# Softmax two heads at a time, and the last chunk's final stages sequence by sequence

## What was changed

For blocks 1 and 2 the mask addition scales by the negative and takes the minimum, so the negated maximum comes out of it and the separate negation goes; the four heads are handed on in two groups of two, from the maximum to the turning on TensorE. The second products of the experts are issued as two steps with a semaphore each; in chunks 0 to 2 those of one tile now stand in the list behind half of the first products of the next. For the last chunk everything behind the attention (output product, experts, norm, last product, store) is done for one sequence of 256 tokens and then for the other, and the experts' weights are loaded twice for it. A number of places from unit 90 on are other numbers.

```diff
 
 PLACE = {
     "up": [20.361, 37.774, 53.282, 69.2, 84.763, 103.509, 123.675, 150.322],
-    "up end": [35.49, 52.243, 66.359, 84.262, 100.699, 123.811, 147.706, 164.324],
+    "up end": [35.49, 52.243, 66.359, 84.262, 100.699, 123.295, 147.706, 164.324],
     "m norm": [17.582, 33.706, 50.292, 66.056, 81.912, 97.369, 120.398, 147.186],
-    "m final": [19.93, 35.985, 51.948, 68.347, 84.357, 99.748, 122.714, 149.431],
-    "a norm": [3.377, 20.163, 36.916, 52.263, 68.917, 84.488, 101.558, 116.342, 131.609, 150.183, 166.089],
-    "a final": [7.866, 22.012, 40.506, 55.564, 72.704, 88.512, 104.539, 119.432, 135.547, 153.576, 168.822],
+    "m final": [19.93, 35.985, 51.948, 68.347, 84.357, 99.748, 122.714, 149.477],
+    "a norm": [3.377, 20.163, 36.916, 52.263, 68.917, 84.488, 101.558, 116.342, 131.609, 150.183, 165.05],
+    "a final": [7.866, 22.012, 40.506, 55.564, 72.704, 88.512, 104.539, 119.432, 134.701, 153.576, 168.822],
     "trig": [3.589, 20.401, 35.517],
-    "out": [17.616, 33.486, 49.425, 65.605, 81.749, 97.151, 113.474, 129.833, 145.534, 161.861, 177.973, 194.882],
-    "first": [137.43, 168.366, 179.31, 201.305],
-    "z norm": [141.577, 174.923, 183.457, 207.201],
-    "z final": [144.398, 176.596, 185.493, 212.617],
-    "last": [145.545, 178.406, 187.993, 221.687],
+    "out": [17.616, 33.486, 49.425, 65.605, 81.749, 97.151, 113.474, 129.833, 145.534, 161.755, 177.973, 191.6,
+        194.901],
+    "first": [137.43, 169.55, 179.31, 193.854, 198],
+    "z norm": [141.577, 174.923, 183.064, 198.2, 202.6],
+    "z final": [144.398, 176.596, 185.493, 201.6, 205.384],
+    "last": [145.545, 178.406, 187.993, 204.573, 209.491],
     "q0 first": [-0.458, 2.946],
     "k0 first": [-0.054, 2.321, 1.654, 3.267],
     "q0": [-0.46, 1.879, 2.452],
     "q2": [0.073, 1.078],
     "k2": [-0.167, 0.282, 4.809, 2.078, 2.91],
     "v2": [1.691],
-    "out 2": [-0.229, -0.152, 0.28, 0.9],
-    "experts": [0.314, 0.533, 1.113, 0.998],
-    "z stats": [-0.298, 0.784, 0.756, 1.406, 2.27],
-    "z parts": [0.874, 2.977, 1.615, 0.743],
-    "last step": [0.67],
+    "out 2": [-0.233, -0.229, 0.066, 0.655],
+    "experts": [0.513, 0.533, 1.635, 1.133, 0.603],
+    "experts of one": [0.1, 0.5, 0.9, 0.875, 0.856],
+    "z parts of one": [0.057, 0.541, -0.395, -0.359],
+    "z stats of one": [-0.631, 1.464, 1.458, 1.5, 2.246],
+    "z stats": [-0.298, 0.784, 0.657, 1.406, 2.27],
+    "z parts": [0.874, 2.977, 2.496, 0.743],
+    "last step": [0.67, 1.463],
     "a stats": [0.101, 1.202, 1.481, 1.791, 2.6],
     "m stats": [-0.005, 1.086, 0.904, 1.25, 1.935],
     "down": [0.802],
...
 
 
+BOTH = 2
+
+
+def sequences(h):
+    return (0, 1) if h == BOTH else (h,)
+
+
+def parts_of(n):
+
+    return (0, 1) if (2, n) == ORDER[-1] else (BOTH,)
+
+
+def span(h):
+
+    return slice(0, 512) if h == BOTH else slice(256 * h, 256 * h + 256)
+
+
+def tokens(i):
+
+    return (0, 4) if i[0] != "z" or i[1] == BOTH else (2 * i[1], 2 * i[1] + 2)
+
+
+def norm_span(i):
+    return span(i[1]) if i[0] == "z" else span(BOTH)
...
     def down(self, q, c, m):
         self.banked("down", q, c, m)
 
-    def first(self, n, t, m):
+    def first(self, n, t, m, h):
         us = [self.dp.take() for _ in range(2)]
-        self.add("first", n, t, m, us)
+        self.add("first", n, t, m, h, us)
         self.dp.give(*us)
 
-    def second(self, n, t):
-        self.banked("second", n, t)
-
-    def last(self, n, m):
-        self.banked("last", n, m)
+    def second(self, n, t, h):
+        u = self.dp.take()
+        self.add("second", n, t, h, 0, u)
+        yield
+        self.add("second", n, t, h, 1, u)
+        self.dp.give(u)
...
             for m in range(4):
                 self.at(x + r * c + PLACE["down"][0] + m * r / 4, self.down, q, c, m)
 
-    def tail(self, n):
-
-        x = PLACE["out"][ITEM[2, n]]
+    def tail(self, n, h):
+
+        part = n + (h == 1)
+        x = PLACE["out"][ITEM[2, n] + (h == 1)]
         for m in range(4):
-            self.at(x + PLACE["out 2"][m], self.out, 2, n, m)
-        x = PLACE["first"][n]
+            self.at(x + PLACE["out 2"][m], self.out, 2, n, m, h)
+        x = PLACE["first"][part]
+        a, b, c, d, step = PLACE["experts" if h == BOTH else "experts of one"]
         for t in range(4):
-            a, b, c, step = PLACE["experts"]
-            self.at(x + step * t + a, self.first, n, t, 0)
-            self.at(x + step * t + b, self.first, n, t, 1)
-            self.at(x + step * t + c, self.second, n, t)
-        i = ("z", 0, n)
-        x, y = PLACE["z norm"][n], PLACE["z final"][n]
-        self.over(self.stats(i), [x + z for z in PLACE["z stats"]])
-        self.over(self.final(i), [y + z for z in PLACE["z parts"]])
+            self.at(x + step * t + a, self.first, n, t, 0, h)
+            self.at(x + step * t + b, self.first, n, t, 1, h)
+            self.over(self.second(n, t, h), [x + step * t + c, x + step * t + d])
+        i = ("z", h, n)
+        x, y = PLACE["z norm"][part], PLACE["z final"][part]
+        self.over(self.stats(i), [x + z for z in PLACE["z stats" if h == BOTH else "z stats of one"]])
+        self.over(self.final(i), [y + z for z in PLACE["z parts" if h == BOTH else "z parts of one"]])
         for m in range(4):
-            self.at(PLACE["last"][n] + PLACE["last step"][0] * m, self.last, n, m)
+            self.at(PLACE["last"][part] + PLACE["last step"][0 if h == BOTH else 1] * m, self.last, n, m, h)
 
...
                     nh = HEADS[layer(g)]
                     per = 4 // nh
                     s = ssr.buf(ss_of[g])
-                    e.wait_ge(*g_norm.of(g))
                     for k, u in enumerate(us):
                         bank = dp.buf(u)
                         e.wait_ge(*dp.over(u))
                         for x in range(per):
                             for hh in range(nh):
+                                e.wait_ge(*g_norm.of(g, hh // 2))
                                 r = e.transpose(bank[:, 128 * (nh * x + hh):128 * (nh * x + hh) + 128],
                                                 s[:, hh, 128 * (per * k + x):128 * (per * k + x) + 128], ident[:, :])
                         r.then_inc(*p_tr.up(g, k))
                                              p[:, nh * kt + hh, :], start=(kt == 0), stop=(kt == kts - 1))
                     r.then_inc(*p_va.up(g))
                 elif kind == "out":
-                    L, n, m, u = a
+                    L, n, m, h, u = a
+                    sp = span(h)
                     w = piece(n, "o", L, m)
                     e.wait_ge(*ready(n, "o", L, m))
-                    e.wait_ge(*d_cx.of(16 * ITEM[L, n] + 14))
+                    e.wait_ge(*d_cx.of(16 * ITEM[L, n] + (12 if h == 0 else 14)))
                     e.wait_ge(*dp.over(u))
-                    product(dp.buf(u)[:, :], [(part(w, 128 * c, 128 * c + 128), (CX[:, 0, c, :], CX[:, 1, c, :]))
-                                              for c in range(4)]).then_inc(*p_out.up(L, n, m))
-                    uses(p_out, (L, n, m), n, ("o", L, m))
+                    product(dp.buf(u)[:, sp], [(part(w, 128 * c, 128 * c + 128), (CX[:, 0, c, sp], CX[:, 1, c, sp]))
+                                               for c in range(4)]).then_inc(*p_out.up(L, n, m, h))
+                    uses(p_out, (L, n, m, h), n, ("o", L, m))
                 elif kind == "up":
...
                                               for j in range(4)]).then_inc(*p_down.up(q, c, m))
                     uses(p_down, (q, c, m), n, *names)
                 elif kind == "first":
-                    n, t, m, us = a
-                    w, x = ST[:, weights.stage(number(n, "experts", 3, t)), :], X[:, t, 512 * n:512 * n + 512]
-                    e.wait_ge(*ready(n, "experts", 3, t))
-                    e.wait_ge(*d_xo.of(2, n, t))
+                    n, t, m, h, us = a
+                    sp, name = span(h), ("experts", 3, t)
+                    w = ST[:, weights.stage(number(use(n, h), *name)), :]
+                    x = X[:, t, 512 * n:512 * n + 512][:, sp]
+                    e.wait_ge(*ready(use(n, h), *name))
+                    e.wait_ge(*d_xo.of(2, n, t, h))
                     for u in us:
                         e.wait_ge(*dp.over(u))
-                    for h in range(2):
-                        p = slice(64 * h, 64 * h + 64)
-                        r = e.matmul(dp.buf(us[h])[:, :], w[p, 128 * m:128 * m + 128], x[p, :], start=True, stop=True)
-                    r.then_inc(*p_first.up(n, t, m))
+                    for z in range(2):
+                        p = slice(64 * z, 64 * z + 64)
+                        r = e.matmul(dp.buf(us[z])[:, sp], w[p, 128 * m:128 * m + 128], x[p, :], start=True, stop=True)
+                    r.then_inc(*p_first.up(n, t, m, h))
                 elif kind == "second":
-                    n, t, u = a
-                    w = ST[:, weights.stage(number(n, "experts", 3, t)), :]
```

(189 more changed lines are left out.)

53 lines of the change are left out of this document (29 added, 24 removed).

## The program it belongs to

```python
# block 2 (x: after block 1)
scores = einsum('bhtd,bhsd->bhts', q, k) / sqrt(32)
scores = where(mask, -inf, scores)
y = einsum('bhts,bhsd->bhtd', softmax(scores), v)
x = x + y @ Wo.T
# block 3
h = gelu(einsum(x by groups of 64, W1) + b1)      # 64 -> 256 in each of 8 groups
h = einsum(h, W2) + b2                            # 256 -> 64
h = layernorm(h) * ln_g + ln_b
h = h * (1 + scale) + shift                       # from the condition
out = x + silu(h) @ out_W + out_b
```

## The kernel as it stood

| | |
|---|---|
| median of 3 runs | 2109.55 us (2108.85 to 2112.38) |
| profiled execution | 2117.35 us, span 2115.6 us |
| PE busy | 1915.5 us, 91% of the span |
| DVE, ACT, POOL busy | 54%, 49%, 38% |
| PE busy from 1700 to 1800 us | 98.56 us |
| PE busy from 1850 to 1900, 1900 to 1950, 2000 to 2050 us | 37.78, 39.71, 33.94 us |
| PE busy from 2050 to 2085 us | 26.75 us |
| granted clock, whole span; 1800 to 1850; 2085 to 2116 us | 0.955; 1.00; 0.71 |

### Its profile

One profiled execution on the slowest core, in us unless ns is written; L12 is line 12 of the kernel. 1 busy time (PEld: TensorE's weight loads), 2 busy tenths in 40 slices (PEclk: granted clock), 3 DMA queues, 4 the chain that ended last, 5 costly groups with the idle time before them and its releaser, 6 DMA issues.

```text
span 2115.6 us, 34827 instructions
## 1 busy us (share of the span) xinstructions
PE 1915.5 (91%) x12718; PEld 1505.6 (71%) x12718; DVE 1135.6 (54%) x3157; ACT 1033.2 (49%) x2453; POOL 794.3 (38%) x1093
## 2 busy tenths in 40 slices
PE   4789999999999999998999999979999899978775
PEld 3567777888778878886878777768866677746453
DVE  5756345644543355447655775565555665456442
ACT  3643323432333344444565464555576465486753
POOL 4556652111125232246666443336432423233220
PEclk9899999999999999999999999989999999988988
DMA  7236767555444445444446325424323433412210
GB/s 263 85 130 205 239 226 263 183 197 187 160 139 174 171 164 175 149 140 140 145 168 216 139 92 176 153 90 145 109 92 125 170 120 130 161 64 73 82 61 30
DMA packets 97642, 313.76 MB, mean 148 GB/s; under 512 B 11457, under 2 KB 12225, under 8 KB 95937
## 3 DMA queue, kind: packets, MB, share of 16 engines
q1 hardware_dynamic: 97472, 311.54, 42.7%
HBM read 241.50 MB, written 66.58 MB: 146 GB/s over the span
## 4 chain that ended last, share of the span: by engine, by line
PE 68%; DVE 13%; ACT 7%; issue 6%; POOL 4%; DMA 1%; SPq 0%; POOLq 0%; DVEq 0%; ACTq 0%
PE B L186 62%; PE B L189 6%; DVE SS L210 2%; ACT SS L192 2%; POOL R L204 2%; DVE FB L207 2%; DVE T L204 1%; ACT FB L192 1%; DVE PT L198 1%; DMA ST<-in_wpack 1%; DVE FB L204 1%; POOL SS L201 1%; ACT L192 1%; POOL W L204 1%; ACT GF L192 1%
## 5 line engine op out<-in xcount | busy, mean ns | idle before, releaser
L201 POOL TENSOR_SCALAR SS<-SS,NM 128x256 f32<-128x256 f32 (+1 forms) x640 | 292.9, 477 | 796.2 <-DVE NM L216 796.0
L186 PE MATMUL B<-HM,W 128*128 128x512 f32 x2304 | 535.6, 393 | 15.2 <-DVE HM L207 9.1
L186 PEld LDWEIGHTS B<-HM,W 128*128 128x128 f32 x2304 | 435.0, 189 | 109.2 <-DVE HM L207 10.0
L186 PE MATMUL B<-G,W 128*128 128x512 f32 x1536 | 402.6, 413 | 26.1 <-DVE FB L207 9.7
L186 PEld LDWEIGHTS B<-G,W 128*128 128x128 f32 x1536 | 293.7, 197 | 97.9 <-issue 18.6
L192 ACT ACTIVATE SS<-SS,NM 128x256 f32<-128x256 f32 (+1 forms) x512 | 240.6, 471 | 214.0 <-DVE NM L201 213.7
L186 PE MATMUL B<-HA,W 128*128 128x512 f32 x864 | 226.9, 414 | 7.1 <-DVE HA L204 7.1
L189 PE MATMUL B<-ident,SS 128*128 128x128 f32 x1152 | 176.1, 291 | 35.1 <-POOL SS L201 27.4
L186 PEld LDWEIGHTS B<-HA,W 128*128 128x128 f32 x864 | 168.8, 199 | 47.1 <-DVE HA L204 7.5
L204 DVE TENSOR_TENSOR G<-FB,G 128x512 fp32r<-128x512 f32 x128 | 101.2, 793 | 162.0 <-ACT G L192 161.8
L189 PEld LDWEIGHTS B<-ident,SS 128*128 128x128 f32 x1152 | 127.9, 145 | 70.3 <-POOL SS L201 33.1
(11 more groups left out here) (108 smaller groups left out, 2645.0 us busy)
## 6 DMA issues: line engine op xcount, KB each, us to landing
W<-kept SPq DMA_DIRECT2D x357, 512.0 KB, 4.3
kept<-W SPq DMA_DIRECT2D x119, 512.0 KB, 4.8
ST<-in_wpack SPq DMA_DIRECT2D x135, 256.0 KB, 2.9
Y<-in_adaw SPq DMA_DIRECT2D x12, 1024.0 KB, 5.9
out_xT<-X SPq DMA_DIRECT2D x16, 256.0 KB, 2.1
FB<-FB SPq DMA_DIRECT2D x52, 64.0 KB, 2.9
X<-in_xT SPq DMA_DIRECT2D x1, 3072.0 KB, 13.5
FB<-in_pos SPq DMA_DIRECT2D x4, 256.0 KB, 5.6
```

The costliest lines, as they stand in the source:

```text
L186: return self.real.matmul(*a, **k) if self.real is not None else self
L201: return self.real.tensor_scalar(*a, **k) if self.real is not None else self
```

## A guess before measuring

In the second half TensorE was taken as bound by order, idling for other engines, with one serial sequence at the end. 2109.55 - 10 (last chunk) - 7 (softmax and experts) = 2092.5 us, range 2079 to 2106.

## Timing with the edit

Change in run time: -1.4%.

The changed kernel takes 2082.17 us (median of four runs, 2079.02 to 2083.83), the kernel before 2110.97 us (2108.85 to 2113.03) in the runs beside it. The ratio is 0.9855 with a 95% interval of 0.9831 to 0.9879: 28.8 us faster, inside the range of 2079 to 2106 us, and well beyond the 17 us that were forecast.

The account below looks back on a forecast made before the run.

Parts of the forecast that it names:

- the 17 us that were forecast: Whole kernel: the summed gain, 10 us at the last chunk plus 7 us for softmax and experts, from 2109.55 to 2092.5 us.
- 7 us for softmax and experts together: Softmax and expert stage: 7 us gained for both, out of 24.9 us of TensorE's waits for GpSimd's scores and Gelu.
- Doubled reciprocals eat most of what the negation gave: Softmax: removing the separate negation gains little, as reciprocals are doubled; no size of its own, inside the 7 us.
- Half of the steps beside Exp can be hidden: Softmax: half of 2.08 us of ScalarE instructions and about as much beside them can be hidden, where the chain runs through.
- Fewer table loads: Expert stage: closer places put four Gelu groups into fewer units, so some 1.28 us loads go; inside the 7 us.
- 10 us were left for it: Last chunk in two halves: 15 us off the tail, 10 us left after the output product's cost and ScalarE's order.
- Statistics and Silu of one sequence: Tail, second half alone: statistics and Silu shrink from 20.7 us to an estimated 12.
- the last product and store: Tail, second half alone: last product and store shrink from 16.1 us to about 10.
- The step that gives some back: Last chunk: ScalarE must finish the first half's Silu before the second half's last expert output; no size of its own.
- The first sequence's output product: Last chunk: about 5.6 us, half of 11.16, now ahead of the last attention unit's values, partly in idle time.
- 256 columns cost as much as 512: Output and last products: halves cost as much as wholes, 24 us more, gains pay 17, about 2117 us; slower 0.06.

## Review

### Why the prediction was right on the side and the range, and where it was wrong

**The main cause** of the 28.8 us is the softmax of blocks 1 and 2: the negation is gone and four heads are handed on as two groups of two. With that alone in the old kernel the ratio was 0.991, 19.0 us, at the same mean granted clock (0.958); with everything but that it was 0.9936, 13.5 us. The last chunk by single sequences adds 8.0 us by the points (0.9893 without it, 0.9855 with it), and the new places and order of the experts about 3.6 us, which the intervals don't separate from zero.

**The term that was mis-sized: 7 us for softmax and experts together.** It was taken as a part of the 24.9 us that two rows of TensorE's waits held, for GpSimd's scores (12.8 us) and for Gelu (12.1 us). The softmax alone gave 19.0 us, 2.7 times the term; that the total still fell into the range, 3 us above its lower end, owes to the range's width and not to this term. The first of the two rows shrank only to 10.4 us with the softmax alone and stood at 14.5 in the changed kernel. More shrank elsewhere: ScalarE's idle time ahead of Exp, 207.9 us before and 113.3 with the softmax alone; and TensorE's wait for PSUM banks that the maxima set free, a row that the prediction did not use. That one reads, before, from 753 to 2044 us:

```profile
PE B L186 <- DVE NM L210: 5.9, 7, 1.4
```

and with the softmax alone, 750 to 2019 us:

```profile
PE B L186 <- DVE NM L210: 2.3, 4, 0.8
```

TensorE runs the same instructions in the same order in five of the kernels, so its idle time can be set side by side. Between the copies of the attention values of units 63 and 189 it was, in one profiled execution each, in us:

| kernel | all | ahead of score products | ahead of the turnings |
|---|---|---|---|
| before | 111.5 | 14.3 | 19.0 |
| only the negation taken out | 104.1 | 12.6 | 18.3 |
| softmax alone | 97.5 | 7.5 | 15.9 |
| softmax alone, all four banks let go together | 97.7 | 11.3 | 14.7 |
| softmax alone, four heads together behind Exp | 100.6 | 7.5 | 19.8 |

With the maxima in two groups, the first two banks come free two maxima earlier and the next score products can start; with the scaling in two groups, the first two heads can be turned earlier. Each shows in its column when it alone is undone, by 3.8 and 3.9 us. What each is worth in time is not shown: without the early banks the ratio was 0.994 (0.9926 to 0.9954), without the groups behind Exp 0.9921 (0.9908 to 0.9934), against 0.991 (0.9892 to 0.9928), and with the four banks let go together the idle time as a whole did not grow (97.5 and 97.7 us). The Trainium skill, page "Perfetto Trace Analysis", section "Optimizing Tensor Performance", says that independent groups of matmuls should rotate through different PSUM banks so that emptying one overlaps the next group's products; the trace agrees as far as waits go, with 5.9 us of waits for banks before and 2.3 with the earlier release.

**"Doubled reciprocals eat most of what the negation gave": wrong.** With the negation alone taken out the kernel was at 0.996, 8.5 us faster. By the page VectorE's busy time was 1135.6 us before, 1108.1 without the negation, and 1113.8 with the groups of two: the negation cost 27.5 us of VectorE, the second reciprocals 5.7. And the negation stood between the last maximum and the first Exp: the median time from the start of a unit's first maximum to the start of its first Exp was 1.69 us, 1.49 without the negation and 0.80 with the groups.

**"Half of the steps beside Exp can be hidden": not for GpSimd.** From first maximum to first scaling the median for units 64 to 159 was 7.76 us before, 7.56 with the negation alone gone and 7.66 with the groups. VectorE is in order, the reciprocals of a unit stand together just ahead of the next unit's maxima, and in 119 of 128 units both started within 0.3 us of each other. Only TensorE's turning behind GpSimd gained, by the 3.9 us of idle time above. With reciprocals, scaling and turning put back to four heads the kernel with the softmax alone stayed at 0.9921, inside its interval.

**Fewer table loads: they came, with little to show.** ScalarE loaded a table 99 times instead of 107, as forecast in kind; the new places and order of the experts, with which these loads went, are the 3.6 us that are not separated from zero.

**The last chunk: right, and nearly in size.** 10 us were left for it, 15 gained at the end less 5 given back; 8.0 were measured. In the profiled executions the time from the start of the last statistics to the end fell from 36.9 to 21.1 us, and that from unit 189 to those statistics grew from 34.1 to 41.8. Statistics and Silu of one sequence were put at 12 us and took 12.5 (2055.99 to 2068.46), the last product and store at 10 and took 8.6. A part of what the last product saved is the clock, which the prediction left out: the one of the kernel before took 12.86 us at a granted clock of 0.86, the second sequence's 6.03 at 1.00. The step that gives some back was right as well: ScalarE's list has the first sequence's Silu ahead of the second sequence's last expert output. In the timeline of the changed kernel:

```profile
2049.74 1.38 PE L190 MATMUL B<-GF,ST 128*64 128x256 f32 x8
...
2050.43 1.28 ACT L196 ACT_TABLE_LOAD   x1
2051.73 0.60 ACT L196 ACTIVATE FB<-FB,ADA 128x256 f32<-128x256 f32 x1
...
2055.50 0.46 ACT L196 ACTIVATE Y<-B,CV 128x256 f32<-128x256 f32 x1
```

The last expert product ended at 2051.1 and its output was read at 2055.50, 4.4 us later. The first sequence's output product, put at 5.6 us ahead of the last unit's values, took 5.99 there.

**"256 columns cost as much as 512", the way to the other side, did not come about.** 48 products took 5.99 us, 125 ns each, where those of 512 columns took 11.16 us, 232 ns each, both at a granted clock of 1.00. The Trainium skill, page "TensorE: Matmul & The Clock Gate", section "Back-to-back issue gap", gives 262 and 518 cycles for the gap behind an isolated product, an estimate of 109 and 216 ns at 2.4 GHz, and 131 ns for a product of 512 columns in a stream with its weight loads. The trace agrees on the halving and is somewhat above the first two; with the 131 ns it does not agree, as these products, with a weight load each, took 232 ns.

**What stays open.** How the 10.6 us of the groups divide between earlier banks, earlier Exp and earlier turning is not shown: the points are 6.3 us for the banks and 2.3 for what stands behind Exp, but the intervals touch, and the traces give 3.8 and 3.9 us of idle time. The share of the experts' new order against that of the other places was not tried.

### What to carry to other kernels

An operation of 0.2 us between two engines, repeated in every unit, is priced by all that queues behind it on both engines, and not by the one row of TensorE's waits that names the end of the chain: 128 of them were worth 8.5 us here. When a hand-over is cut into smaller groups, look at which resource the first group sets free (here PSUM banks) and whether the next engine's list lets it start earlier; where the next step stands at a fixed later place, as the reciprocals did, it starts no earlier. And compare the waits with all of the engine's idle time before a wait that came back is taken for lost time: with the four banks let go together one row grew by 3.8 us and the whole did not. At a program's end, where one serial sequence runs, two halves that overlap shorten it as long as the products scale with their columns.

### What was not expected of the hardware

Halving the columns of a product halved its time even at 256 columns with one weight load for each (125 against 232 ns, both at a granted clock of 1.00). Switching ScalarE's table cost 1.30 us from the load's start to the next function's (2050.43 to 2051.73), and it came right behind the last Gelu.
